# Loading the stack of k's parts in one transfer instead of three

**Trace summary.** The page is one execution under the profiler, slowest core; times in us unless marked ns, Lnnn a source line. Parts: engine busy times, 40 slices in busy tenths (PEclk is TensorE's granted clock), DMA queues, the critical chain, the costliest instruction groups (busy, mean ns, idle before and its releaser), DMA issues.

```text
span 942.0 us, 22163 instructions
## 1 busy us (share of the span) xinstructions
PE 858.2 (91%) x7299; PEld 595.5 (63%) x7299; DVE 536.7 (57%) x1590; ACT 474.1 (50%) x959; POOL 449.5 (48%) x650
## 2 busy tenths in 40 slices
PE   6799999999988879888879999999999899999995
PEld 3366656666646438777446667667676577777774
DVE  2778778787887363333246776877676513333221
ACT  2176767777756204333113666666665644444442
POOL 5334455555433317777345455665552524444440
PEclk9589999999999889999987999999999999999998
DMA  3454454544312027777643333333331000000000
GB/s 104 128 148 120 134 140 111 146 119 127 97 55 70 11 108 252 289 288 255 175 127 97 112 96 108 99 101 103 102 105 54 3 1 12 12 11 11 11 12 22
DMA packets 70858, 95.97 MB, mean 102 GB/s; under 512 B 8067, under 2 KB 58531, under 8 KB 66179
## 3 DMA queue, kind: packets, MB, share of 16 engines
q1 hardware_dynamic: 68291, 89.95, 30.8%
q0 software_dynamic: 2496, 5.12, 2.0%
HBM read 51.74 MB, written 19.33 MB: 75 GB/s over the span
## 4 chain that ended last, share of the span: by engine, by line
PE 57%; DMA 11%; DVE 11%; issue 8%; POOL 7%; SPq 2%; ACT 2%; DVEq 0%; POOLq 0%; ACTq 0%
PE banks L1605 8%; PE banks L1791 8%; PE banks L1782 8%; PE banks L1570 8%; PE banks L1590 7%; DMA q_stack<-qk_dram 5%; DVE nmax L1173 4%; DMA q_stack<-mT 4%; PE banks L1547 3%; PE banks L1587 3%; POOL routed_y L860 3%; PE banks L1497 2%; POOL work L853 2%; PE banks L1567 2%; PE banks L1615 2%
## 5 line engine op out<-in xcount | busy, mean ns | idle before, releaser
L1173 DVE TENSOR_REDUCE nmax<-banks 128x2 f32<-128x512 f32 (+1 forms) x448 | 298.9, 686 | 131.1 <-PE banks L1570 126.9
L983 ACT ACTIVATE stage<-banks 128x512 f32<-128x512 f32 x448 | 260.3, 600 | 125.2 <-PE banks L1590 121.5
L1570 PE MATMUL banks<-k_stack,q_stack 72*128 72x256 bf16 (+1 forms) x1024 | 181.6, 271 | 18.3 <-DMA q_stack<-qk_dram 10.7
L1590 PE MATMUL banks<-q_stack,k_stack 75*128 75x256 bf16 (+1 forms) x1024 | 172.8, 262 | 4.2 <-DMA q_stack<-mT 2.3
L1570 PEld LDWEIGHTS banks<-k_stack,q_stack 72*128 72x128 bf16 x1024 | 91.7, 101 | 59.2 <-DVE nmax L1173 26.6
L1605 PE MATMUL banks<-stage,v 128*32 128x256 f32 (+1 forms) x2048 | 124.3, 360 | 1.4 <-ACT stage L983 1.4
L1791 PEld LDWEIGHTS banks<-late 128*128 128x128 f32 x768 | 98.9, 192 | 38.2 <-issue 38.2
L1590 PEld LDWEIGHTS banks<-q_stack,k_stack 75*128 75x128 bf16 x1024 | 89.5, 98 | 49.4 <-issue 23.6
L1080 ACT ACTIVATE late<-banks,late 128x512 f32<-128x512 f32 x96 | 66.0, 687 | 83.6 <-PE banks L1782 83.6
L787 POOL TENSOR_TENSOR work<-work 128x512 f32<-128x512 f32 x32 | 37.1, 1158 | 139.6 <-ACT work L966 139.6
L1791 PE MATMUL banks<-late 128*128 128x128 f32 x768 | 99.8, 275 | 0.0
(11 more groups left out here) (200 smaller groups left out, 1302.6 us busy)
## 6 DMA issues: line engine op xcount, KB each, us to landing
late<-late SPq DMA_DIRECT2D x39, 578.0 KB
k_stack<-qk_dram SPq DMA_DIRECT2D x96, 192.0 KB
q_stack<-qk_dram SPq DMA_DIRECT2D x96, 192.0 KB
qk_dram<-work SPq DMA_DIRECT2D x64, 192.0 KB, 2.3
late<-L_ffn_W SPq DMA_DIRECT2D x16, 256.0 KB, 6.2
late<-routed_y SPq DMA_DIRECT2D x8, 256.0 KB, 4.8
out<-x SPq DMA_DIRECT2D x7, 256.0 KB, 2.3
x<-L_attn_x SPq DMA_DIRECT2D x3, 512.0 KB, 8.1
```

The lines of the kernel that those rows point to most:

```text
L983: act.activation(probs[:, m % RING, j:j + heads, q0:SEQ], ps_st[:, a.bank(b, u, T_BANKS), 0:heads * (SEQ - q0)].rearrange("p (h q) -> p h ...
L1173: dve.tensor_reduce(nmax[:, b.pair, qt, h:h + heads], ps_s[:, a.bank(b, u, S_BANKS), :].rearrange("p (h k) -> p h k", h=heads), AX.X, ALU.max,
L1570: last = pe.matmul(bank[:, h, :], q_stack[0:STACK, b.ring, h0 + h, qt * P:(qt + 1) * P], k_stack[0:STACK, b.ring, h0 + h, 0:keys], start=n ...
L1590: last = pe.matmul(bank[:, h, :], k_stack[0:SHIFT + PARTS, b.ring, h0 + h, kt * P:(kt + 1) * P], q_stack[0:SHIFT + PARTS, b.ring, h0 + h, ...
```

**Old kernel.**

- median of 3 runs: 941.4 us (940.72 to 945.4)
- profiled execution: time, span: 943.76 us, 942.0 us
- busy: PE, DVE, ACT, POOL: 91%, 57%, 50%, 48%
- chain that ended last: PE, DMA, DVE, issue: 57%, 11%, 11%, 8%
- of it `q_stack<-qk_dram`, `q_stack<-mT`: 5%, 4%
- stack loads of k, of q: 96 and 96, of 192 KB each
- idle time of PE, PEld before L1570, ended by the stack loads: 10.7 us, 8.2 us
- granted clock of TensorE: 0.959

**Computes.**

```python
scores = jnp.einsum('bhqd,bhkd->bhqk', q, k) * SCALE
attn = jax.nn.softmax(scores, axis=-1)
out = jnp.einsum('bhqk,bhkd->bhqd', attn, v)
...
att = jnp.einsum('bhtd,bhsd->bhts', q, k) / math.sqrt(D)
att = jnp.where(causal, att, -jnp.inf)
att = jax.nn.softmax(att, axis=-1)
```

**Change tried.** One transfer fills all 72 rows of `k_stack`: its source goes over part and feature together (24 entries), each of them read for 3 rows next to each other. Before, three transfers each put all three parts of the 8 features into 24 rows. To fit k's new order of rows, q's three transfers take the form that k's had. `QK_DMAS`, the number of completions that a batch waits for, falls from 6 to 4. The products in a score are the same ones, in another order of rows.

```diff
-        QK_DMAS = 2 * PARTS
+        QK_DMAS = 1 + PARTS
...
                     parts = qk_dram[b.ring].rearrange("s c i h t -> s c i (h t)")
-                    every = [HD, PARTS, HEADS * SEQ]
+                    every = [PARTS * HD, PARTS, HEADS * SEQ]
                     blocks = [slice(part * PARTS * HD, (part + 1) * PARTS * HD) for part in range(PARTS)]
+                    sp.dma_start(k_stack[0:STACK, b.ring, :, :], parts[1].rearrange("c i n -> (c i) n").unsqueeze(1).to_broadcast(every))\
+                        .then_inc(sig.stacked, 16)
+                    sp.wait_ge(sig.q_bounced, bounced)
                     for rows in blocks:
-                        sp.dma_start(k_stack[rows, b.ring, :, :], parts[1].rearrange("c i n -> i c n")).then_inc(sig.stacked, 16)
-                    sp.wait_ge(sig.q_bounced, bounced)
-                    for part, rows in enumerate(blocks):
-                        sp.dma_start(q_stack[rows, b.ring, :, :], parts[0, part].unsqueeze(1).to_broadcast(every))\
-                            .then_inc(sig.stacked, 16)
+                        sp.dma_start(q_stack[rows, b.ring, :, :], parts[0].rearrange("c i n -> i c n")).then_inc(sig.stacked, 16)
```

**Predicted.** The prediction took the sync queue's bounce and stack-load chain to bind only at exposed attention batches. Gains of 5, 3 and 3 us made 11 at most, cut by a quarter to 8: 933.5 us, range 928 to 940.

**Outcome.** Run time went down by 0.6%.

The changed kernel took 936.36 us (median of 22 runs, 932.09 to 944.52) against 944.12 us (939.02 to 948.82) for the kernel before beside it: ratio 0.994, 95% interval 0.9922 to 0.9958 (the quotient of the two medians alone is 0.992).

A forecast was written before the change was run, and what follows sets the result against it.

The forecast's parts named there:

- the chain of stack loads: Sync queue, per batch: bounce, six stack loads, next bounce after they land; slack in steady state at 15.9 us between bounces.
- 1.4 us a batch from two issues saved: Sync queue's stack loads: two issues of 0.64 us and the gaps behind them vanish, the least gain in landing.
- three gaps at the start of the first attention: Early bounces of the first attention, where the chain has no slack: three gaps times 1.7 us, 5 us gained.
- other waits taking over: Discount of a quarter on the at most 11 us gained at exposed batches, leaving 8 us.
- 3 us of excess over 15.9: Later bounce gaps at 88.04, 121.19 and 138.84 us: give back up to 1.3, 1.7 and 0.6 us, so 3.
- 3 us from the second attention: Two early batches of the second attention, with gaps of 12.6 and 12.0 us, gain 3 us.
- The bound of 18.9 us on the whole: TensorE's idle time before its stack-fed instructions, 18.9 us, taken as a further bound on the gain.
- The sum of 8 us: Both attentions' exposed batches: 11 us at most, less a quarter, gives a gain of 8 us.
- the way to the other side: 576 KB transfer served ahead of q's parts, uneven engines later: 1 us lost at eight exposed places, 949 us; slower 0.04.
- The issue times: Sync queue issues of 0.80, about 0.64 and 0.38 us, read as 8 outer entries using part of sixteen engines, 24 more.

**Why the prediction was right in its direction and place, and too high per batch.**

The main cause of the measured gain (ratio 0.994, interval 0.9922 to 0.9958), as far as the runs tell, is that k's 576 KB of a batch are spread over more DMA engines. In the first batch's stack loads the mean share of the sixteen engines is 0.48 to 0.55 before, with one window at 0.38; with 24 outer entries it is 0.69 to 0.77 while k's bytes move. The Trainium skill, "DMA: Bandwidth & Descriptors", "Why a DMA increments its semaphore by 16 and not by 1", makes it 12 engines instead of 8; the trace agrees, as 12/16 is 0.75 and 8/16 is 0.50.

Four further kernels bear on whether the spread or the smaller number of issues pays:

- With the changed kernel's single transfer kept and four tiny loads put behind it, q's loads were issued later than in the kernel before (2.41 against 2.16 us after k's first), and the kernel still took 0.996 of the time before (0.993 to 0.9991). So the earlier issue of q's loads is not the cause.
- With k in two transfers of 12 entries it took 0.9958 (0.9939 to 0.9977). So the single transfer is not needed.
- With k and q merely exchanging forms, three transfers of 8 entries each, it took 1.0017 (0.9984 to 1.005). So the other form of q is not the cause.
- With k in three transfers of 24 entries to every third row, as many issues as before, the share was 0.69 to 0.74 in the first batch, against 0.47 to 0.54 in the same windows with the forms exchanged. Read at the same mean granted clock it was 3.3 us faster than that kernel (errors 0.6 each), from which it differs in k's loads alone. But it was only 0.7 us faster than the kernel before on the same chip (errors 0.6 and 0.3), and its ratio, 1.0002 (0.9967 to 1.0036), shows no gain.

So the wider spread is seen directly, and no kernel without it gained. That it pays by itself is not shown: all kernels that gained also had k's loads issued in less queue time (0.84 us for one and 1.63 for two in the first batch, against 2.12 before).

Point by point:

- The forecast said that the chain of stack loads binds only early in each attention. Right: by second traces of both kernels the first attention went from 270.3 to 268.0 us and the second from 248.4 to 247.4, and further on in the first one the bounces lie 15.9 us apart in both.
- The forecast took at least 1.4 us a batch from two issues saved, up to 2.5 with the spread, 1.7 in the middle. This term failed, and in two ways. The queue did save 1.2 us of issues, but q's issues hide behind the data, as the four tiny loads show, so the issues saved are no lower bound. And the spread brought less: from its first load to landing the first batch took 10.19 and 9.74 us in the two traces of the kernel before and 9.17 and 9.42 in those of the changed one, so 0.3 to 1.0 us less. One reason is that only k's half is spread. If q's eight engines are among k's twelve, the busiest engine's bytes fall by a sixth, which by an estimate from the about 7 us in which the engines were moving the batch before is 1.2 us at most. Another is that the same bytes cost more engine time when spread: the queue's share of all engines rose from 30.8 and 31.0% to 32.6 and 32.7%.
- The forecast's sum had three gaps at the start of the first attention at 1.7 each, 5 us. They shrank from 41.0 and 40.7 us together (two traces) to 39.7 and 39.2, by 1.0 to 1.8. The second gap did not move at all, 13.48 us before and after: the landing came earlier, and the next bounce then waited 1.6 us instead of 0.7 (1.6 instead of 1.0 in the second traces) for GpSimd's split of the next q and k. Discounting a quarter for "other waits taking over" was the right thought and too little. These rows of the waits of the sync queue, from 28 to 44 us (waiter, what it waited for: us in total, times, longest), show it, first before, then after. The wait for the loads is 0.4 us longer after although they land earlier, because it begins 1.2 us sooner, when the fewer issues are done:

```profile
SPq L211 <- DMA q_stack<-qk_dram: 6.0, 1, 6.0
...
SPq L635 <- POOL work L791: 0.7, 1, 0.7
```

```profile
SPq L211 <- DMA q_stack<-qk_dram: 6.4, 1, 6.4
...
SPq L635 <- POOL work L790: 1.6, 1, 1.6
```

- The forecast read 3 us of excess over 15.9 out of three gaps in the middle (17.2, 17.65, 16.5 us) of a single trace. In a second trace of the same kernel these gaps are 16.6, 16.4 and 16.0 us, and in that of the changed one 16.9, 15.9 and 15.9, together 0.2 us less. Most of that excess was scatter of one execution.
- The forecast took 3 us from the second attention. It gave 1.2 us in the first pair of traces and 1.1 in the second.
- The bound of 18.9 us on the whole was no sound one: it added the idle times of matmuls (10.7) and weight loads (8.2), which can run at the same time, and in a second trace of the same kernel the two were 6.9 and 6.9.
- The sum of 8 us was thus too high for what the loads give: about 3.3 us in the two attentions by the second traces (2.3 and 1.1), 3.9 us when the times of both are read at the same mean granted clock, 0.957, from a straight line through all runs (941.7 and 937.9). The difference of the means, 942.5 us over 62 runs of the kernel before and 937.3 over the 22 of the changed one, is 5.2 us, and about 1.3 of it (0.0022 at 0.61 us per 0.001) goes with the mean granted clock, 0.9558 against 0.9580. The range forecast, 928 to 940 us, began 1.4 us under the 941.4 us known then, so that a gain of 3.9 us, half of the 8, falls into it as well. That 936.36 us came within 3 us of the 933.5 forecast is in part luck, as the clock helped. So is the gain of over 0.5%: read at one clock it is 0.4%, 3.9 of 941.7 us. And the 7.8 us between the two medians owe a part to the runs of the kernel before beside it, at 944.12 us, where its 62 later runs have a mean of 942.5.
- That the uneven engines finish later, the way to the other side, did not show: no kernel with the wider spread was measurably slower than before.
- The issue times were misread as a sign of how many engines a transfer uses. An issue of 8 entries of 512 bytes took 0.30 us (median of 128), less than a bounce of 128 partitions (0.37). One of 24 entries of one row each took 0.70 and k's single one of 24 entries, three rows each, 0.81, both longer than each of the three before it (0.64). So their length does not tell the number of engines.

Left open: why k in three transfers of 24 entries to every third row took 1.0002 of the time before (0.9967 to 1.0036), though its two attentions took 516.7 us, against 518.7 to 523.0 in the kernel before and 515.4 to 516.4 in the changed one. Its trace has 20 us at 1.2 GHz in the sorting stretch, which then took 58.2 us instead of 51.0, but read at the same granted clock it still stands 2.4 us (errors 0.6 and 0.4) above the changed kernel. The strided rows and the longer issue of k's three loads (2.32 us in the first batch, against 0.84) differ together, so a cost of either one, or scatter, stays possible. Open as well is why the kernel with the forms exchanged stands 2.6 us above the kernel before at one clock (errors 0.6 and 0.3), which its ratio does not show. Whether the change itself moves the clock is open too: its granted clock was a little higher in the runs, but the traces of one kernel differ as much from each other.

**What to carry to other kernels.**

Read the outermost count of a transfer's patterns before its size: raising it from 8 to 24, with the same bytes, moved k's loads from about half to three quarters of the DMA engines. Price such a gain from where the data land, not only from the issues that vanish, and only in the batches where nothing else stands close behind. And trace the kernel before twice when the expected gain is under 1%: here one trace's excess of 3.4 us, in exactly the exposed stretch, looked like something to win, and its 10.7 us of TensorE's idle time behind the stack loads were 6.9 in the next trace of the same kernel.

**What the runs showed of the hardware.**

- At 89.9 MB in the queue (up to 90.5 with tiny loads), more engines meant more engine time in total, as shares of the sixteen engines' span: 32.6 to 32.8% with one or two wide transfers of 24 or 12 entries, 31.7% with three to every third row, 30.8 to 31.0% with 8 entries.
- The sorting stretch took 50.8 to 58.8 us for the same work, with its granted clock at 0.50 (1.2 GHz) for a few us or for up to some 24; the traces with 0.50 for 20 us or more are those of 58 us and above. Kernels that differ only in tiny loads fell on either side (51.1 with two, 58.5 with four), and the changed kernel itself took 51.0 in one trace and 54.8 in the other.
- The last MLP began at a granted clock of 0.73 to 0.84 for 8 us in four of nine traces and at 1.00 in five, which is 1.7 us. TensorE had been busy 2.60 of 4 us just before in both cases. Both traces of the kernel before were among the four and both of the changed one among the five, but k with 8 entries and the forms exchanged was among the five and two kernels with a wider spread among the four; what decides it stays open.
